# Six stages of a perceiver on one core: the first turns of each stage issued inside the last turns of the stage ahead

## The chip, the cores and the metric

The kernel runs on one core of a Trainium2 chip. Its engines are TensorE (PE; PEld is its weight load), VectorE (DVE), ScalarE (ACT), GpSimd (POOL) and SyncE (SP), which issues the transfers. The metric is the time of one execution on the device in microseconds (us). All times of traces are us from the first instruction of the profiled execution.

## What is computed

Two layers of a perceiver on x (64 batches, 32 tokens, 128 features) with a context of 257 tokens each. Every step adds its result to x, and reads the layer norm of x:

```
x = x + _L0_xattn_ref(_layernorm(x, axis=-1), ctx_1024, ctx_1024, ...)   # 16 heads of 8, 257 keys per batch
x = x + _L0_attn_ref(_layernorm(x, axis=-1), ...)                        # rotary self-attention, 32 keys
x = x + _L0_ffn_ref(_layernorm(x, axis=-1), ...)                         # soft mixture, 512 slots, gelu
x = x + _L1_xattn_ref(_layernorm(x, axis=-1), ctx_1024, ctx_1024, ...)
x = x + _L1_attn_ref(_layernorm(x, axis=-1), ...)                        # left/right comparison, threshold, softmax
x = x + _L1_ffn_ref(_layernorm(x, axis=-1), ...)                         # quantized gate, up and down products, silu
```

The soft mixture builds its slots per batch, as `slots = einsum('bsd,bset->betd', xn, dispatch)`, sends them through w1, gelu and w2 and combines them back. In the last step activations are rounded to 8 bits and weights to -1, 0, 1 with one scale each.

## The kernel before

**Tiling.** The 2048 rows of x lie in SBUF as G = 16 groups of 128 rows (`x_all`), four batches (BG = 4) in a group. All six stages run over the groups one after the other: `xattn` (layer 0), `self`, `moe`, `xattn` (layer 1), `cmp`, `ffn`. The seams between them are named A to E below: A is cross-attention to self-attention, B self-attention to mixture, C mixture to cross-attention of layer 1, D that to the comparison, E comparison to feed-forward.

**Who sets the order.** Nothing is scheduled by a tool. Each stage has one function per engine (`self_pe`, `self_act`, `self_dve`, `self_pool` and so on), which writes that engine's instructions in the order in which they run; every engine runs its own in that order and waits on semaphores. So an instruction that waits holds up all that stand behind it on its engine. A stage is software-pipelined: a turn `body(g, ...)` holds work of several groups. `over_groups` (L156) runs turns 0 to 16 of cross-attention, with turn 16 the drain of group 15. `pipeline` (L165) runs turns -lead to G+lag-1, the middle ones in a loop on registers; self-attention has lead 2 and lag 1, comparison 3 and 1, feed-forward 2 and 2. `moe_turns` (L1075) runs turns -4 to 16 without a loop. Only at the end of one stage's function does the next one's begin, on every engine.

**The steps that are spoken of below.** The layer norm is in three parts: `ln_stats` (VectorE, L212 and L214), `ln_pow` (Pool, L220 and L222) and `ln_apply` (VectorE, L230). In cross-attention a group is drained by `recip` (L490, VectorE), `rec_blocks` (L595, Pool), `rec_T` (PE L316, ScalarE L435), `pv` (L305, PE: the value product), `scale_out` (L510, VectorE), `own_heads` (L605 to L610, Pool), `project_out` (L322, PE) and `update` (L517, VectorE), which counts up `x_upd`. In self-attention PE projects q and k (L693) and v (L698), VectorE's `rotary` (L797) reads them, Pool's `blocks` (L842 to L850) builds the masked operands, PE makes the scores (L706), VectorE the maxima (L814), ScalarE the exp, VectorE the probabilities `s_p` (L826), PE their transposes (`turn_probs`), the value product (`values`, L723) and the output product (L731), and VectorE the update (L833). Pool's four mask products `wo_masked` (L864) are made at the start of that stage. The mixture norms once more in `norms` (L1135, L1137) and `rms` (L1142) with two operations of Pool between (L1261, L1263); PE transposes (`norm_T`, L968) and makes the logits (L973), VectorE takes the maxima per slot (`disp_max`, L1152); the slots go through `hidden` (L1011), gelu on ScalarE (L1109) and `combine` (L1020), and `ch_copy` (L1175), `turn_ch`, `chT_copy` and `project_out` (L1035) bring the result back. In the comparison, `left_right` (L1288, L1289) and `compare` (L1294) are PE's, `c_val` (L1341) and the 0/1 blocks `c_bd` (L1368) VectorE's.

**PSUM.** Eight banks of 512 floats a partition. Cross-attention has its scores in banks 0 to 3, keys and values in 4, transposes in 5 and 6, outputs in 7. Self-attention has scores in 0, q and k in 5, v and the output product side by side in 6. The feed-forward has gate and up products in 0 and 1, its transposes in 2 and 3.

The waits at the head of the mixture show how a stage starts:

```
pe.wait_ge(s["x_upd"], 2 * G)
pe.wait_ge(s["seT_sb"], 1)
pe.wait_ge(s["f_wmean"], 2)
moe_turns(body)
```

## Time and profile before

| what | value |
|---|---|
| median of three runs | 1020.0 us (1019.96 to 1021.62) |
| the profiled execution, its own time | 1017.24 us |
| its span, first to last instruction | 1015.4 us |
| mean granted clock of TensorE | 0.903 |
| busy: PE, DVE, ACT, POOL | 87%, 70%, 71%, 36% of the span |
| first update of the mixture's x and last | 418.9, 623.5 us |

The span is what the profile sees, 1.8 us less than the execution's own time. A busy PE is not PE at its peak, since its rows also hold waiting; read the busy shares as an average over six stages with different limits. The granted clock is 1.00 for 2.4 GHz and 0.50 for 1.2 GHz.

### The profile page before, as it was taken

What the parts mean: (1) busy time and instruction counts of PE and PEld (TensorE: products, weight loads), DVE (VectorE), ACT (ScalarE), POOL (GpSimd) and SP (SyncE); (2) the same over time, 40 slices, a digit from 0 to 9 for tenths busy, and PEclk for the clock granted to TensorE, in tenths of its full rate; (3) what the DMA queues carried; (4) which work ended last, traced back from release to release, by engine and by line L of the source; (5) the groups of instructions that cost most, each with busy time, mean ns of one, the idle gap of its engine ahead of it and who ended that gap; (6) DMA issues with size and microseconds to landing.
All of it is one profiled execution on the core that took longest, in us unless ns stands there. A gap on an engine that the chain in (4) does not pass through costs nothing. (4 is left out here: it accounts for less than half of the span.)

```text
span 1015.4 us, 27640 instructions
## 1 busy us (share of the span) xinstructions
PE 882.4 (87%) x8074; PEld 580.2 (57%) x8074; DVE 706.9 (70%) x1999; ACT 721.4 (71%) x2021; POOL 368.4 (36%) x756
## 2 busy tenths in 40 slices
PE   6999999998688857999999997999999999693443
PEld 4777777775577732444444434777777777351111
DVE  3788778777588846555555542777877787586886
ACT  4888888886254525898889874888888888233555
POOL 3455455443567621110111002445544553331110
PEclk9999999999699977999999998999999999655555
DMA  6111111110000000000000000111111110000000
GB/s 208 44 31 37 35 39 33 36 37 23 1 1 0 1 1 0 2 1 1 1 1 1 2 1 11 38 36 36 36 36 36 36 36 13 1 0 1 1 21 21
DMA packets 23523, 22.71 MB, mean 22 GB/s; under 512 B 2224, under 2 KB 22960, under 8 KB 23344
## 3 DMA queue, kind: packets, MB, share of 16 engines
q1 hardware_dynamic: 23472, 22.06, 7.2%
q8 instruction: 28, 0.46, 0.2%
q14 instruction: 23, 0.19, 0.1%
HBM read 21.00 MB, written 1.05 MB: 22 GB/s over the span
## 5 line engine op out<-in xcount | busy, mean ns | idle before, releaser
L422 ACT ACTIVATE probs<-scores_ps,neg_max 128x257 f32<-128x257 f32 x512 | 236.1, 474 | 28.4 <-DVE neg_max L483 28.1
L483 DVE TENSOR_REDUCE neg_max<-scores_ps 128x1 f32<-128x257 f32 x512 | 184.4, 417 | 44.2 <-PE scores_ps L283 43.9
L291 PE MATMUL bank<-cols_first,probs 128*128 128x128 f32 x1024 | 147.6, 276 | 0.8 <-DVE x_all L517 0.8
L220 POOL TENSOR_SCALAR veps<-mv 128x1 f32<-128x1 f32 x96 | 21.5, 224 | 324.3 <-DVE mv L214 324.1
L1109 ACT ACTIVATE probs<-scores_ps 128x512 f32<-128x512 f32 x205 | 111.5, 617 | 22.1 <-PE scores_ps L1011 17.8
L291 PEld LDWEIGHTS bank<-cols_first,probs 128*128 128x128 f32 x1024 | 115.7, 141 | 19.1 <-issue 16.5
L283 PE MATMUL scores_ps<-kT,q_bd 32*128 32x257 f32 x1024 | 111.4, 432 | 2.0
L422 ACT ACTIVATION_READ_ACCUMULATOR probs<-scores_ps,neg_max 128x1 f32 x512 | 104.2, 203 | 0.0
L605 POOL TENSOR_TENSOR oH<-oT 128x256 f32<-128x256 f32 x32 | 23.2, 725 | 194.2 <-DVE oT L510 194.2
L502 DVE COPY v_key<-bank 128x256 f32<-128x256 f32 x128 | 54.3, 425 | 48.4 <-PE bank L270 30.8
L1011 PE MATMUL scores_ps<-xw,disp 32*128 32x512 f32 x410 | 85.6, 651 | 0.0
L578 POOL TENSOR_TENSOR ctxT<-ctxT,cols_first 128x256 f32<-128x256 f32 x128 | 77.0, 612 | 10.4 <-DMA ctxT<-in_ctx_main 10.4
L283 PEld LDWEIGHTS scores_ps<-kT,q_bd 32*128 32x128 f32 x1024 | 58.1, 185 | 24.7 <-ACT probs L422 9.7
L1020 PE MATMUL bank<-probs,combT 128*32 128x512 f32 x512 | 65.2, 602 | 0.6 <-ACT probs L1109 0.6
L587 POOL TENSOR_TENSOR q_bd<-qT,cols_first 128x128 f32<-128x128 f32 x128 | 49.9, 402 | 24.1 <-PE scores_ps L283 12.2
L222 POOL TENSOR_TENSOR rstd<-veps,pow_half 128x1 f32<-128x1 f32 x96 | 55.4, 577 | 8.0
L1011 PE MATMUL bank<-xw,disp 32*128 32x512 f32 x102 | 57.4, 642 | 0.0
L495 DVE COPY pT<-bank 128x512 f32<-128x512 f32 x64 | 43.9, 687 | 5.5 <-PE bank L291 2.3
L1424 PE MATMUL scores_ps<-identb,f_xq 128*128 128x128 bf16 x16 | 4.6, 286 | 49.3 <-DVE f_xq L1506 49.3
L495 DVE COPY pT_odd<-bank 128x512 f32<-128x512 f32 x64 | 43.9, 685 | 4.4 <-PE bank L291 2.2
L415 ACT ACTIVATE kT<-bank,cols_first 128x256 f32<-128x256 f32 x64 | 30.4, 474 | 20.8 <-DVE v_key L502 20.4
L268 PE MATMUL bank<-ctxT,cols_first 128*128 128x256 f32 x128 | 43.0, 419 | 1.8 <-ACT kT L415 1.8
(209 smaller groups left out, 1966.0 us busy)
## 6 DMA issues: line engine op xcount, KB each, us to landing
ctxT<-in_ctx_main SPq DMA_DIRECT2D x128, 128.0 KB, 2.0
cols_last<-in_cols_last SPq DMA_DIRECT2D x1, 1057.5 KB, 9.5
x_all<-in_x SPq DMA_DIRECT2D x1, 960.0 KB, 7.3
cols_moe<-in_cols_moe SPq DMA_DIRECT2D x1, 769.0 KB, 7.8
cols_self<-in_cols_self SPq DMA_DIRECT2D x1, 646.0 KB, 8.4
out_x<-x_all SPq DMA_DIRECT2D x1, 512.0 KB, 3.0
out_x<-x_all SPq DMA_DIRECT2D x1, 384.0 KB, 2.6
cols_first<-in_cols_first SPq DMA_DIRECT2D x1, 371.5 KB, 3.0
```

Of the source, the lines that this page charges most:

```text
L222: pool.tensor_tensor(rstd[:], veps[:], pow_half[:], ALU.pow).then_inc(s["ln_rstd"], 1)
L283: pe.matmul(bank[c][:, 0:KM + 1], q_bd[own, b].rearrange("p h q -> p (h q)"), kT[own, b, :], start=True, stop=True).then_inc(s["s_mm"], 1)
L291: mm = pe.transpose(PTB[k][:, (c % 2 * KB + kb) * P:(c % 2 * KB + kb + 1) * P], probs[:, b, c, kb * P:(kb + 1) * P], ident[:])
L422: nc.scalar.activation(probs[:, b, c, :], bank[c][:, 0:KM + 1], ACT.Exp, bias=neg_max[:, b, c:c + 1], scale=1.0, accum_out=row_sum[:, b, c ...
L483: dve.tensor_reduce(neg_max[:, b, c:c + 1], bank[c][:, 0:KM + 1], AX.X, ALU.max, negate=True).then_inc(s["mx_sb"], 1)
L495: dve.tensor_copy(probsT[b % 2][:, 0:NC // 2].rearrange("p c k q -> p (c k q)"), ONE[:, :]).then_inc(s["pt0_sb"], 1)
L502: dve.tensor_copy(v_key[:, b].rearrange("p k d -> p (k d)"), KVB[:, KM:KM + KB * D]).then_inc(s["v_sb"], 1)
L578: pool.tensor_tensor(ctxT[:, b, :], ctxT[:, b, :], ctx_last[:, bass.ds(BG * g + b, 1)].broadcast_to([P, KM]), ALU.subtract).then_inc(ctx_d ...
L587: pool.tensor_tensor(q_bd[:, b], qT[:, b * S:(b + 1) * S].unsqueeze(1).broadcast_to([P, HC, S]), head_mask[:].unsqueeze(2).broadcast_to([P ...
L1011: pe.matmul(RING[n % len(RING)][:, :], disp[own, g % 2, k * P:(k + 1) * P], xw[own, g % 2], start=True, stop=True).then_inc(s["m_h_mm"], 1)
L1020: mm = pe.matmul(bank[7][32 * b:32 * b + 32, :], combT[:, g % 2, k, 32 * b:32 * b + 32], h_act[:, k % 2, b], start=(k == 0), stop=(k == NK ...
L1109: nc.scalar.activation(h_act[:, k % 2, b], RING[n % len(RING)][:, :], ACT.Gelu).then_inc(s["m_h"], 1)
```

## The change

Each stage's function takes a turn (or, in cross-attention, a part) as argument, and the stage ahead calls it from its last turns on each engine:

- A: in turn 15 and 16 of cross-attention stand the norm of groups 0 and 1, in turn 16 turns -2 and -1 of self-attention on PE and ScalarE, `self_rotary` of group 0 on VectorE and, behind `own_heads`, `self_blocks` of group 0 on Pool. The mask products (`out_masks`) move into turn 15 of Pool.
- B: turns 14, 15 and 16 of self-attention hold turns -4, -3 and -2 of the mixture.
- C: turn 15 of the mixture holds the vl product, norm, transpose, query projection and first key/value product of layer 1 (the parts "x", "q" and "kv"); turn 16 the second ("kv1").
- D: turn 16 of cross-attention holds turns -2 and -1 of the comparison, turn 15 its first norm.
- E: turns 14, 15 and 16 of the comparison hold turns -2, -1 and 0 of the feed-forward.
- Banks: self-attention's q and k go to bank 1, v to 3, the output product stays in 6; vl goes to bank 5; the feed-forward's gate and up products go to 5 and 6, its first transpose to 7. The last output product of the mixture goes to bank 6.

`self_rotary`, `self_blocks`, `out_masks`, `moe_norm` and `cmp_ln_apply` are functions with the instructions that stood in the stage's own functions before (`moe_norm` is `ln_pow` and the operations of L1261 and L1263).

The diff, cut to its core (a line with @@ names the function):

```
-        def pipeline(eng, body, lead, lag):
+        def pipeline(eng, body, lead, lag, turn=None, placed=0):
...
+            if turn is not None:
+                apart(turn)
+                return
...
-            for g in range(-lead, first):
+            for g in range(placed - lead, first):
...
@@ xattn_pe, turns 15 and 16
+                if l == 0 and not cur:
+                    self_pe(pe, -2)
+                if l and not cur:
+                    cmp_pe(pe, -2)
...
                 if prev:
                     pv(g - 1, 3)
+                if l == 0 and not cur:
+                    self_pe(pe, -1)
+                    slots_and_sums_pe(pe)
+                if l and not cur:
+                    cmp_pe(pe, -1)
...
@@ xattn_pool
                     rec_blocks(g - 1)
+                    if l == 0 and not cur:
+                        ln_pow(pool, 1, 1)
+                    if l and not cur:
+                        cmp_pool(pool, -2)
                     own_heads(g - 1)
+                    if l and not cur:
+                        cmp_pool(pool, -1)
...
                     slot_rms(pool)
+                    ln_pow(pool, 1, 0)
+                    out_masks(pool)
...
+                if l == 0 and not cur:
+                    self_blocks(pool, 0)
...
-        QKB, VOB, PB = bank[5], bank[6], bank[7]
+        QKB, VB, OB, PB = bank[1], bank[3], bank[6], bank[7]
...
@@ self_pe
             def project_v(g):
-                at_least(pe, "x_upd", G + g - 2)
-                pe.matmul(VOB[:, 0:D], xnT[:], w_s["wv"][:], start=True, stop=True).then_inc(s["s_v_mm"], 1)
+                at_least(pe, "s_v_sb", g)
+                pe.matmul(VB[:, 0:D], xnT[:], w_s["wv"][:], start=True, stop=True).then_inc(s["s_v_mm"], 1)
...
+                if isinstance(g, int) and g >= G - 2:
+                    moe_pe(pe, g - G - 2)
...
@@ self_dve, behind s_p of the turn
+                if isinstance(g, int) and g >= G - 2:
+                    moe_dve(dve, g - G - 2)
                 if near(-1):
                     dve.wait_ge(s["s_out_mm"], g)
                     dve.wait_ge(s["xb_ready"], G + g)
...
@@ self_pool
                 if near(-1):
                     add_bias(pool, 1, g - 1, r_s["bo"])
+                if isinstance(g, int) and g >= G - 2:
+                    moe_norm(pool, g - G + 2)
                 if near(1):
-                    blocks(g + 1)
+                    self_blocks(pool, g + 1)
...
@@ moe_pe, hidden of group 0, slot 0
+                    if g == 0:
+                        pe.wait_ge(s["x_upd"], 2 * G)
+                        pe.wait_ge(s["f_wmean"], 2)
...
@@ moe_pe, turns 15 (last) and 16
+                if last:
+                    xattn_pe(pe, 1, "x")
...
+                if last:
+                    xattn_pe(pe, 1, "q")
...
+                if g == G:
+                    xattn_pe(pe, 1, "kv1")
                 if prev:
                     project_out(g - 1)
...
                     combine(g, 2)
+                if last:
+                    xattn_pe(pe, 1, "kv")
+                if now:
                     combine(g, 3)
...
@@ moe_act
-                    for k in range(1, NK):
-                        gelu(g, k)
+                    gelu(g, 1)
+                if g == G - 1:
+                    xattn_act(act, 1, "x")
+                if near(0):
+                    gelu(g, 2)
+                if g == G - 1:
+                    xattn_act(act, 1, "q")
+                if near(0):
+                    gelu(g, 3)
...
@@ cmp_pe; cmp_act, cmp_dve, cmp_pool alike
+                if isinstance(g, int) and g >= G - 2:
+                    ffn_pe(pe, g - G)
+
+            pipeline(pe, body, 3, 1, turn, 3)
```

**Pool at seam B**, from the bias of group 13 in turn 14 of self-attention (`s_kT` to `s_kbd_sb` are the blocks of group 15, `xb` is a bias row, `m_rn_sb` belongs to the mixture's norm). Before:

```order
L239 TENSOR_TENSOR xb<-x_all,row_rest 128x128
L842 TENSOR_TENSOR s_kT<-qk_rot 128x128
L843 TENSOR_TENSOR s_qT<-qk_rot 128x128
L846 TENSOR_TENSOR s_qbd_sb<-s_qT,cols_first 128x512
L850 TENSOR_TENSOR s_kbd_sb<-s_kT,cols_self 128x512
L239 TENSOR_TENSOR xb<-x_all,row_rest 128x128 x2
```

and now:

```order
L243 TENSOR_TENSOR xb<-x_all,row_rest 128x128
L224 TENSOR_SCALAR veps<-mv 128x1
L226 TENSOR_TENSOR rstd<-veps,pow_half 128x1
L1396 TENSOR_SCALAR m_cl<-m_ss_sb 128x1
L1398 TENSOR_TENSOR m_rn_sb<-m_cl,pow_half 128x1
L927 TENSOR_TENSOR s_kT<-qk_rot 128x128
L928 TENSOR_TENSOR s_qT<-qk_rot 128x128
L931 TENSOR_TENSOR s_qbd_sb<-s_qT,cols_first 128x512
L935 TENSOR_TENSOR s_kbd_sb<-s_kT,cols_self 128x512
L243 TENSOR_TENSOR xb<-x_all,row_rest 128x128
```

The four operations of the mixture's norm of group 0 stand ahead of the blocks of group 15.

**PE at seam C**, from the output product of mixture group 14 in turn 15 (`w2` lies in `cols_moe`, `combT` is the combine operand; the rows with `cols_last` are layer 1's). Before:

```order
L1035 MATMUL bank<-cols_moe,chT 128x128 x4
L1020 MATMUL bank<-probs,combT 32x512 x8
L1028 MATMUL bank<-cols_first,ch 128x128 x4
L1035 MATMUL bank<-cols_moe,chT 128x128 x4
L385 MATMUL bank<-cols_first,cols_last 128x64
L254 MATMUL bank<-cols_first,xn 128x128
L260 MATMUL bank<-xnT,cols_last 128x128
L268 MATMUL bank<-ctxT,cols_last 128x256
L270 MATMUL bank<-cols_last,ctxT 128x128 x2
L268 MATMUL bank<-ctxT,cols_last 128x256
L270 MATMUL bank<-cols_last,ctxT 128x128 x2
L283 MATMUL scores_ps<-kT,q_bd 128x257 x4
```

and now:

```order
L1142 MATMUL bank<-cols_moe,chT 128x128 x4
L1124 MATMUL bank<-probs,combT 32x512 x4
L272 MATMUL bank<-ctxT,cols_last 128x256
L274 MATMUL bank<-cols_last,ctxT 128x128 x2
L1124 MATMUL bank<-probs,combT 32x512 x4
L1135 MATMUL bank<-cols_first,ch 128x128 x4
L272 MATMUL bank<-ctxT,cols_last 128x256
L274 MATMUL bank<-cols_last,ctxT 128x128 x2
L1142 MATMUL bank<-cols_moe,chT 128x128 x4
L287 MATMUL scores_ps<-kT,q_bd 128x257 x4
```

The first key/value product stands inside the combine products of group 15, the second ahead of the last output product, and the scores follow that directly; vl, transpose and query projection have moved further up.

**PE at seam D**, from the transposes of the reciprocals of group 15 (`rec_b`) to the first comparison. Before:

```order
L316 MATMUL bank<-cols_first,rec_b 128x128 x4
L305 MATMUL bank<-pT_odd,v_key 32x128 x8
L322 MATMUL bank<-cols_last,oS 128x128
L1283 MATMUL bank<-cols_first,xn 128x128
L1288 MATMUL scores_ps<-xnT,cols_last 32x128
L1289 MATMUL scores_ps<-xnT,cols_last 32x128
L1283 MATMUL bank<-cols_first,xn 128x128
L1294 MATMUL scores_ps<-c_lr_sb 32x32 x4
```

and now:

```order
L320 MATMUL bank<-cols_first,rec_b 128x128 x4
L1422 MATMUL bank<-cols_first,xn 128x128
L1427 MATMUL scores_ps<-xnT,cols_last 32x128
L1428 MATMUL scores_ps<-xnT,cols_last 32x128
L309 MATMUL bank<-pT_odd,v_key 32x128 x8
L1422 MATMUL bank<-cols_first,xn 128x128
L1433 MATMUL scores_ps<-c_lr_sb 32x32 x4
L1427 MATMUL scores_ps<-xnT,cols_last 32x128
L1428 MATMUL scores_ps<-xnT,cols_last 32x128
L326 MATMUL bank<-cols_last,oS 128x128
```

Transpose and left/right products of group 0 stand ahead of the last value product, those of group 1 ahead of the last output product.

## Rows read from the trace of the kernel before

**Rows 1.** Windows view, PE: stretch, length, busy (instructions), granted clock, DMA share, GB/s.

```profile
250.00:256.00 6.00, 1.70 (x22) 0.94 0.00 0
354.00:366.00 12.00, 7.43 (x103) 1.00 0.00 0
368.00:380.00 12.00, 6.13 (x11) 0.50 0.01 2
623.80:628.20 4.40, 2.45 (x11) 0.90 0.00 0
```

**Rows 2.** Timeline, seam A: start, length, engine, line, operation, output and inputs, [idle before].

```profile
251.70 0.65 PE L305 MATMUL bank<-pT_odd,v_key 128*32 128x128 f32 x16 [1.21 <-issue]
...
254.87 1.47 POOL L864 TENSOR_TENSOR wo_masked<-cols_self,cols_first 128x128 f32<-128x128 f32 x4
...
259.04 2.07 PE L693 MATMUL bank<-xnT,cols_self 128*128 128x128 f32 x8 [0.66 <-ACT xnT L763]
...
261.15 1.13 DVE L797 SCALAR_TENSOR_TENSOR qk_rot<-bank,cols_self 128x128 f32<-128x128 f32 x4 [2.83 <-PE bank L693]
...
266.07 1.91 PE L706 MATMUL scores_ps<-s_kbd_sb,s_qbd_sb 128*128 128x128 f32 x8
```

**Rows 3.** Timeline, self-attention's last turns.

```profile
352.68 0.46 POOL L842 TENSOR_TENSOR s_kT<-qk_rot 128x128 f32<-128x128 f32 x1 [1.24 <-PE scores_ps L706]
...
354.65 1.04 POOL L850 TENSOR_TENSOR s_kbd_sb<-s_kT,cols_self 128x512 f32<-128x512 f32 x1
...
357.01 1.05 PE L706 MATMUL scores_ps<-s_kbd_sb,s_qbd_sb 128*128 128x128 f32 x8
...
358.10 0.69 DVE L814 TENSOR_REDUCE s_negmax<-scores_ps 128x16 f32<-128x512 f32 x1 [1.44 <-PE scores_ps L706]
...
366.36 0.29 DVE L833 TENSOR_TENSOR x_all<-bank,xb 128x128 f32<-128x128 f32 x1 [4.17 <-PE bank L731]
```

**Rows 4.** Timeline, the mixture's first turns.

```profile
366.56 0.28 DVE L212 BATCH_NORM_STATS2 stats<-x_all 128x6 f32<-128x128 f32 x1
...
369.64 0.57 POOL L1263 TENSOR_TENSOR m_rn_sb<-m_cl,pow_half 128x1 f32<-128x1 f32 x1
...
371.67 2.04 PE L973 MATMUL bank<-seT,xrT 128*128 128x512 f32 x2 [0.55 <-ACT xrT L1083]
...
375.55 0.69 DVE L1152 TENSOR_REDUCE d_max<-bank 128x16 f32<-128x512 f32 x1 [0.16 <-PE bank L979]
```

**Rows 5.** Source view of the mixture's update: durations min/median/max in ns, first and last start.

```profile
L1200 DVE SCALAR_TENSOR_TENSOR x_all<-bank,c_rec_sb,x_all x16: 350/351/352, 418.9 to 623.5; 128x128 f32<-128x128 f32 x16
```

**Rows 6.** Timeline, seam C.

```profile
619.94 0.69 DVE L1175 COPY ch<-bank 128x512 f32<-128x512 f32 x1 [1.53 <-PE bank L1020]
...
631.23 1.24 PE L283 MATMUL scores_ps<-kT,q_bd 32*128 32x257 f32 x8
...
632.35 1.28 ACT L422 ACT_TABLE_LOAD   x1
...
633.64 0.48 ACT L422 ACTIVATE probs<-scores_ps,neg_max 128x257 f32<-128x257 f32 x1
```

**Rows 7.** Timeline, seam D.

```profile
872.08 0.29 DVE L517 TENSOR_TENSOR x_all<-bank,xb 128x128 f32<-128x128 f32 x1 [2.75 <-PE bank L322]
...
875.69 0.63 PE L1289 MATMUL scores_ps<-xnT,cols_last 128*32 128x128 f32 x2
...
878.67 0.19 DVE L1341 TENSOR_SCALAR c_val_sb<-scores_ps 128x32 f32<-128x32 f32 x1
```

**Rows 8.** Timeline, seam E.

```profile
918.19 0.29 DVE L1368 TENSOR_TENSOR c_bd_sb<-c_gT_sb,cols_self 128x128 f32<-128x128 f32 x1
...
919.79 0.28 DVE L212 BATCH_NORM_STATS2 stats<-x_all 128x6 f32<-128x128 f32 x1
...
921.42 0.35 DVE L230 TENSOR_SCALAR xn<-x_all,mv,rstd 128x128 f32<-128x128 f32 x1 [1.07 <-POOL rstd L222]
921.68 0.29 DVE L212 BATCH_NORM_STATS2 stats<-x_all 128x6 f32<-128x128 f32 x1
```

More of the change, by code:

```diff
@@ L344, in body @@
                     pe.wait_ge(s["pt1_sb"], n)
+                    if l and not prev:
+                        pe.wait_ge(s["x_upd"], G * ph)
                     turn(g, 0, 1)
@@ L541, in body @@
                     scale_out(g - 1)
+                if l == 0 and not cur:
+                    self_rotary(dve, 0)
+                    ln_apply(dve, 1, 1)
+                if l and not cur:
+                    cmp_ln_apply(dve, 1)
                 if cur:
@@ L546, in body @@
                     weight_sums(dve)
+                    ln_stats(dve, 1, 0)
+                if l and cur and not more:
+                    ln_stats(dve, 4, 0)
                 if far:
@@ L552, in body @@
                     maxes(g, 3, (0, 1))
+                if l and not cur:
+                    ln_stats(dve, 4, 2)
                 if prev:
                     update(g - 1)
+                if l and not cur:
+                    cmp_ln_apply(dve, 2)
                 if cur:
@@ L562, in body @@
                 if spare:
+                    ln_apply(dve, 1, 0)
                     slot_scale(dve)
-            ln_stats(dve, ph, 0)
-            ln_apply(dve, ph, 0)
-            v_copy(0, 0)
-            v_copy(0, 1)
+                if l and cur and not more:
+                    ln_apply(dve, 4, 0)
+            if part == "kv":
+                v_copy(0, 0)
+                return
+            if part == "kv1":
+                v_copy(0, 1)
+                return
             over_groups(dve, body)
@@ L635, in body @@
                     slot_rms(pool)
+                    ln_pow(pool, 1, 0)
+                    out_masks(pool)
+                if l and cur and not more:
+                    ln_pow(pool, 4, 0)
+                if l == 0 and not cur:
+                    self_blocks(pool, 0)
             if l == 0:
@@ L1034, in project_out @@
                 for j in range(KH):
-                    mm = pe.matmul(KVB[:, 0:D], chT[:, j, :], w2[:, j, :], start=(j == 0), stop=(j == KH - 1))
+                    mm = pe.matmul(out_bank(g)[:, 0:D], chT[:, j, :], w2[:, j, :], start=(j == 0), stop=(j == KH - 1))
                 mm.then_inc(s["m_out_mm"], 1)
             def body(g, near):
-                now, nxt, prev = near(0), near(1), near(-1)
+                now, nxt, prev, last = near(0), near(1), near(-1), g == G - 1
                 if now:
@@ L1208, in body @@
             def body(g, near):
-                nxt, prev = near(1), near(-1)
+                nxt, prev, last = near(1), near(-1), g == G - 1
+                if last:
+                    ln_stats(dve, 3, 0)
+                if g == G:
+                    xattn_dve(dve, 1, "kv")
                 if nxt:
@@ L1213, in body @@
                     ch_copy(g - 1)
+                if last:
+                    ln_apply(dve, 3, 0)
                 if nxt:
@@ L1588, in _ @@
         def _(dve):
-            xattn_dve(dve, 0)
+            ln_stats(dve, 0, 0)
+            ln_apply(dve, 0, 0)
+            for part in ("kv", "kv1", "rest"):
+                xattn_dve(dve, 0, part)
             self_dve(dve)
```

322 lines of the change are left out of this document (198 added, 124 removed).

## The prediction

> **What bounds the kernel now.** I read the timeline over the five seams between the six stages, then the waits that end last in each, then the granted clock in short stretches. Inside a stage the turns overlap and the order of their work is not changed, so a middle turn should cost what it costs now. What can move is a seam: the last turn of a stage drains alone, and the first turns of the next one fill alone. The number to read at each seam is the distance between the last row of the drain and the first row at which the new stage runs at its own pace: 13.7 us at seam A (cross-attention to self-attention, end of the last value product 252.35 to the first scores 266.07) [rows 2]; 9.2 us at B (self to mixture, 366.36 to 375.55) [rows 3, 4]; 13.7 us at C (mixture to cross-attention, 619.94 to 633.64) [rows 6]; 6.6 us at D (872.08 to 878.67) [rows 7]; 3.2 us at E, from the end of the last 0/1 blocks to the feed-forward's norm of group 1 (918.48 to 921.68, less than the others since most of the fill comes behind it) [rows 8]. TensorE's clock belongs to the reading: with 1.70 us busy in the 6 us of the drain at A it falls from 2.4 to 1.2 GHz, and the first scores take 1.91 us, against 1.05 us for the same eight at full clock [rows 1 to 3].
>
> **Start of the program.** The copy of vl now waits for the transpose of xn as well. It is one operation like the 0.28 us one in [rows 8] at most, 0 at least. I take +0.1 us.
>
> **Seam A.** Removed: the four mask products (1.47 us) from the place where the weight product waits for them; they go into turn 15, with ln_pow(1,0), ahead of the reciprocal blocks rec_blocks(15) of the drain, so the drain's value product comes later: 0 to 2.3 us (the masks plus about 0.8 for one pow pair), I take 1.5, end at 253.85. Moved: transposes, project(0), rotary(0) and the blocks of group 0 into the drain. Path after: project(0) 1.04 us at full clock (half of the 2.07 in [rows 2]), rotary 1.13 [rows 2], blocks 3.0 (352.68 to 355.69) [rows 3], hops 0.4: ready at 259.4. PE is not free then: turn_x(1), the slot transposes, project_out(15) and project(1) are queued ahead of scores(0), which makes 260.2. Gain 266.07 - 260.2 = 5.9 us; the scores themselves give another 0.86 (1.91 against 1.05), and about one more turn that ran at half clock gives 1.9 (0.86, and 1.03 for the projections): 8.7 in all. If the clock falls here as before, every PE piece on that path doubles, scores(0) comes at 262.4 and the gain is 3.7. The drain of self-attention, 7.43 us busy of 12, keeps 1.00 [rows 1]; I count about 6 us busy of the 10 us after 251, near to that, so I take **-7.0** (bounds -3.7 and -8.7).
>
> **Seam B.** This seam I read as a loss. Pool's row order is now: xb, moe_norm(0) (four small operations), and only then the blocks of group 15. moe_norm(0) needs ln_stats(2,0), which VectorE has behind s_p(14). Now those blocks run from 352.68 to 355.69, beside the softmax of group 14, and scores(15) follows at 357.01 when s_p(14) and its transposes are done [rows 3]. Afterwards: s_p(14) ends at about 356.4, the chain ln_stats, pow, norm, square, pow takes 3.65 us (366.56 to 369.64+0.57) [rows 4], blocks 3.01: scores(15) starts at 363.1, 6.05 us late. Queued behind it on PE are values(14), project_out(14) and the transposes of group 15; VectorE's max(15) waits for it. PE is empty for six us, so I let it fall to half clock: max(15) at 365.1 against 358.10, +7.0. The last output product, now followed by the update at 366.36, ends 7.0 later, plus 0.8 (turn_probs(15) sits behind the transpose of xr(0)), plus 1.6 for values and output product at half clock: 375.9. logits(0) follows at once, 4.3 us later than now (371.67), and disp_max(0) 4.0 us later than 375.55 after allowing for the three norms that are done already [rows 3, 4]. At full clock the same sum gives +1.0. I take **+4.0**, the row of 368 to 380 with clock 0.50 being the nearest [rows 1]. Bounds: -4.8 (rival 1) to +5. The Trainium skill, page "TensorE: Matmul & The Clock Gate", Part 1, says that the throttled clock is the default and that activity releases it; by it the hole costs the clock, while a clock that stayed would make this term +1 and the total 3 us better. The trace agrees: 0.94 over 250 to 256, then the 1.91 us scores.
>
> **Seam C.** The vl product, the transpose, the query projection and the first key/value product of layer 1 now stand inside mixture turn 15: 2.45 us of PE, the row of 623.8 to 628.2 [rows 1]. That turn alternates PE and ScalarE with no slack to speak of, so all of it is added (bounds 1.0, what ScalarE gets, and 2.7): the copy of ch starts at 622.35, not 619.94. From there to the last update 3.5 us (to 623.5) [rows 5, 6], plus 0.3 for kv(0,1), which hides beside VectorE's copy of chT. scores(0,0) starts as the output product ends, 626.15, against 631.23: -5.1. Then the first exp: now 2.41 us after the scores' start, since they run at half clock and ScalarE's table load of 1.28 us stands before it (632.35 to 633.63) [rows 6]. Afterwards the load runs from about 626.05, beside scores and max, and the first exp comes at 627.35: **-6.3**. Turn 0 of cross-attention is paced by ScalarE's exps, so the clock adds little behind that. Bounds -4 and -8. The Trainium skill, page "ScalarE: Activation LUTs", section "What ACT_TABLE_LOAD costs", puts a drain of about 1.38 us on top of a 1.28 us load; by that this term would be -7.7. The row shows the load alone, with the exp 0.01 us behind it, and the sum goes by the row.
>
> **Seam D.** LN statistics and apply of groups 0 to 2, the transposes, left_right and compare move into the drain. Costs there: left_right(0) and ScalarE's copy stand ahead of the last value product; pairs of 0.63 us at half clock [rows 7], with the copy about 1.5 us; left_right(1) ahead of the last output product, 0.3: update(15) at 873.9, not 872.08. Behind it only ln_apply(2) and ln_stats(3) stand, 1.1 us, ahead of c_val(0): 875.0 against 878.67. **-3.7** (bounds -2.2 and -5).
>
> **Seam E.** Turn -2 of the feed-forward puts cast, statistics, the wait for Pool and ln_apply on VectorE between c_bd(14) and c_val(15): 0.2 + 1.98 (919.79 to 921.42+0.35) [rows 8] = 2.2 us, in turns that are one serial chain, so all on the path. c_bd(15) ends at 918.48 + 2.2 = 920.7 and turn -1 starts there, against 921.68: **-1.0** (bounds +0.5 and -2).
>
> **Other banks.** Separate banks for v and for the output product take away one wait of project_v for the update two groups back. It is not late in a middle turn: 0, both ends within 0.05 us a turn, 0.7 us in 14 turns.
>
> **Sum.** 0.1 - 7.0 + 4.0 - 6.3 - 3.7 - 1.0 = -13.9 us. The profiled execution took 1017.24 us (span 1015.4), so it becomes 1003.3; the median of the three runs is 1020.0, 2.8 above it, and I forecast against that: **1006 us**.
>
> **Rivals.** 1. *Seam B overlaps as the others do* (12%). If Pool's wait were short, max(15) would come 0.8 late, logits(0) at about 368.8 and disp_max(0) at 370.8: B is -4.8 in place of +4, total -22.7, 997 us. For: the same edit gains at four seams. Against: the order of Pool's rows.
> 2. *The clock falls at every seam* (20%). A gives 3.7, C 4.8, D 2.7, E 0.6, B costs 4.6: total -7.1, 1013 us. For: it falls at all seams now [rows 1]. Against: the filled seams hold more PE work.
> 3. *Slower* (4%). The hole at B leaves PE at half clock into the mixture turns. One such turn lasts 13.6 us ((623.5 - 418.9)/15) [rows 5] and is PE's nearly throughout; a whole turn at half clock costs up to 13.6 more. From one whole turn the gain is gone, with two it is 1020 + 13 = 1033 us. Against: PE is dense in these turns and would have to stay throttled for all that.
> 4. *The fill is given back later* (6%): gains at A and C vanish in the first turns, which have other limits; total -1 to -4, 1018 us.
> The forecast keeps 58%.
>
> **Numbers.** 80% of the chance lies in 998 to 1014: the forecast with its bounds (1001 to 1010), most of rival 2 and the near side of rival 1. A measurement of this kernel can tell 0.2%, 2 us: faster by more 0.93, within 0.03, slower by more 0.04.
>
> **What would show it.** Pool's blocks of group 15 about 6 to 7 us after VectorE's max(14), with PE empty before scores(15): B right; blocks right behind s_p(14): B wrong. Clock 1.00 from 252 to 262: A's size right. The exp table load beside the scores of group 0, and a longer mixture turn 15 (by about 2.4 us): C. Middle turns of any stage longer by 0.1 us or more would make the whole forecast wrong, as would a half clock that lasts beyond the first mixture turn.

## The result, and the profile after

The changed kernel takes 1003.4 us in the median (1002.6 to 1004.9), the kernel before 1020.0 in the same set: ratio 0.984, 95% interval 0.982 to 0.986. A second set gave 1002.3 against 1019.5, ratio 0.982 (0.980 to 0.985). The profiled execution took 1002.9 us with a span of 1001.1, against 1017.24 and 1015.4.

To see where the 14.3 us of span went I took the start of the same row in both traces, its **offset** (after minus before), at the x updates of every stage. Inside a stage the offset is flat: +1.60 us at cross-attention's third update and +1.52 at its fourteenth, -5.58 and -5.56 at self-attention's first and twelfth, -0.90 and -0.89 in the mixture at 418.9 and 592.0 of before. So no middle turn became longer, and each seam has one number, the step between two flat stretches:

| term | summed | measured |
|---|---|---|
| start | +0.1 | +1.5 |
| A | -7.0 | -7.1 |
| B | +4.0 | +4.7 |
| C | -6.3 | -6.9 |
| D | -3.7 | -5.0 |
| E | -1.0 | -1.6 |
| sum | -13.9 | -14.4 |

A, C and E rest on these steps in the traces; only B and D were also undone by an edit (below).

**Seam A**, timeline of the changed kernel (start, length, engine, line, operation, idle before); it answers to [rows 2]:

```profile
250.17 1.47 POOL L942 TENSOR_TENSOR wo_masked<-cols_self,cols_first 128x128 f32<-128x128 f32 x4
...
255.15 1.08 PE L309 MATMUL bank<-pT_odd,v_key 128*32 128x128 f32 x16 [1.10 <-issue]
256.16 2.08 PE L772 MATMUL scores_ps<-xnT,cols_self 128*128 128x128 f32 x8
...
258.27 1.13 DVE L881 SCALAR_TENSOR_TENSOR qk_rot<-scores_ps,cols_self 128x128 f32<-128x128 f32 x4 [1.29 <-PE scores_ps L772]
...
262.58 1.13 PE L785 MATMUL scores_ps<-s_kbd_sb,s_qbd_sb 128*128 128x128 f32 x8 [0.23 <-issue]
```

The scores come 3.5 us earlier than in [rows 2] in spite of the later start, and at full clock (1.13 us for 1.91); the rest of the 7.1 is won in the two turns behind them, which ran at full clock as well (262 to 274 us was granted 1.00). But project(0) took 2.08 us, not the 1.04 of the sum, and the value product ended at 256.23, not at 253.85. The windows view (stretch, length, busy of PE, PEld, DVE, ACT and POOL with counts, granted clock, DMA share, GB/s) has the clock at 0.79 there:

```profile
254.00:262.00 8.00, 5.46 (x45) 4.80 (x45) 3.07 (x10) 2.78 (x9) 4.16 (x8) 0.79 0.00 0
```

**Seam B**, which answers to [rows 3, 4]:

```profile
350.20 0.69 DVE L911 TENSOR_TENSOR s_p_sb<-s_e,s_rec_sb 128x512 f32<-128x512 f32 x1
...
353.59 0.57 POOL L1398 TENSOR_TENSOR m_rn_sb<-m_cl,pow_half 128x1 f32<-128x1 f32 x1
...
354.13 0.45 POOL L927 TENSOR_TENSOR s_kT<-qk_rot 128x128 f32<-128x128 f32 x1
...
356.08 1.04 POOL L935 TENSOR_TENSOR s_kbd_sb<-s_kT,cols_self 128x512 f32<-128x512 f32 x1
...
357.22 2.05 PE L785 MATMUL scores_ps<-s_kbd_sb,s_qbd_sb 128*128 128x128 f32 x8 [5.61 <-issue]
...
359.31 0.69 DVE L899 TENSOR_REDUCE s_negmax<-scores_ps 128x16 f32<-128x512 f32 x1 [5.98 <-PE scores_ps L785]
...
371.26 1.91 PE L1074 MATMUL bank<-seT,xrT 128*128 128x512 f32 x2
...
375.00 0.69 DVE L1280 TENSOR_REDUCE d_max<-bank 128x16 f32<-128x512 f32 x1 [0.29 <-PE bank L1080]
```

Here is the hole in its full length. `s_p(14)` ends at 350.9; then come statistics, two pows, norm and square for the mixture (to 354.2), and only then Pool's blocks of group 15 (354.13 to 357.12); scores(15) follow 0.1 us behind, after 5.61 us in which PE stood idle, and take 2.05 us in place of 1.05. max(15) stood 358.10 - 5.57 = 352.53 if the seam had kept the stage's offset; it stands at 359.31, 6.8 us later (summed: 7.0). The blocks begin 7.1 us behind max(14), which starts at 347.01 in this trace, as the prediction wanted to see it. disp_max(0) stands at 375.00 against 375.55.

**Seams C and D**, which answer to [rows 6] and [rows 7]:

```profile
620.74 0.69 DVE L1303 COPY ch<-bank 128x512 f32<-128x512 f32 x1 [0.60 <-PE bank L1124]
...
624.14 1.28 ACT L447 ACT_TABLE_LOAD   x1
624.14 0.71 PE L287 MATMUL scores_ps<-kT,q_bd 32*128 32x257 f32 x8
...
625.43 0.48 ACT L447 ACTIVATE probs<-scores_ps,neg_max 128x257 f32<-128x257 f32 x1
```

The table load starts with the scores, as summed, and the first exp 0.01 us behind its end.

The kernel before, where the last value product had to wait 1.21 us for ScalarE's copies:

```profile
867.93 0.65 PE L305 MATMUL bank<-pT_odd,v_key 128*32 128x128 f32 x16 [1.21 <-issue]
```

and the changed kernel:

```profile
860.26 0.41 PE L1427 MATMUL scores_ps<-xnT,cols_last 128*32 128x128 f32 x2 [1.22 <-ACT xnT L1461]
...
860.51 0.31 PE L309 MATMUL bank<-pT_odd,v_key 128*32 128x128 f32 x3
...
860.64 0.68 PE L309 MATMUL bank<-pT_odd,v_key 128*32 128x128 f32 x13
...
864.92 0.29 DVE L560 TENSOR_TENSOR x_all<-bank,xb 128x128 f32<-128x128 f32 x1 [2.09 <-PE bank L326]
...
865.86 0.19 DVE L1488 TENSOR_SCALAR c_val_sb<-scores_ps 128x32 f32<-128x32 f32 x1
```

Between the starts of the last update of cross-attention and of the comparison's first `c_val` lie 0.94 us, in place of 6.6.

**Seam E**, which answers to [rows 8]; the first row is `c_bd` of group 14, the second `c_val` of group 15, the last the norm of group 1:

```profile
903.42 0.29 DVE L1514 TENSOR_TENSOR c_bd_sb<-c_gT_sb,cols_self 128x128 f32<-128x128 f32 x1
...
905.84 0.18 DVE L1488 TENSOR_SCALAR c_val_sb<-scores_ps 128x32 f32<-128x32 f32 x1
...
907.63 0.28 DVE L216 BATCH_NORM_STATS2 stats<-x_all 128x6 f32<-128x128 f32 x1
```

### The profile page after: what moved, and what is told of

It is laid out like the page before. It is cut to its first block and busy times, and to the rows that moved or that the text cites. A ratio compares the mean times of both kernels' runs of the same rounds, so it can differ in the third digit from the quotient of the medians.

```text
span 1001.1 us, 27644 instructions
## 1 busy us (share of the span) xinstructions
PE 876.3 (88%) x8072; PEld 576.6 (58%) x8074; DVE 706.9 (71%) x1999; ACT 721.3 (72%) x2021; POOL 367.0 (37%) x756
## 3 DMA queue, kind: packets, MB, share of 16 engines
HBM read 21.00 MB, written 1.05 MB: 22 GB/s over the span
## 5 line engine op out<-in xcount | busy, mean ns | idle before, releaser
L1575 PE MATMUL bank<-identb,f_xq 128*128 128x128 bf16 x16 | 4.6, 287 | 49.6 <-DVE f_xq L1657 49.6
L440 ACT ACTIVATE kT<-bank,cols_last 128x256 f32<-128x256 f32 x64 | 30.4, 475 | 20.5 <-DVE v_key L545 20.2
```

Source lines behind the costliest of these rows:

```text
L440: nc.scalar.activation(kT[:, b, 0:KM], KVB[:, 0:KM], ACT.Identity, bias=b_x[l]["bk"][:, 0:1], scale=1.0).then_inc(s["kT_sb"], 1)
```

## Experiments

Each kernel is the changed one with a small edit, if nothing else is said. Measured terms are again offsets against the one trace of before, each from one trace; medians are of 5 to 6 runs (10 for the kernel before), and 0.2 to 0.3% (2 to 3 us) is the half width of their intervals. The changed kernel itself has two medians, 1003.4 and 1002.3 us.

### Seam B: the order on Pool

```
-                if isinstance(g, int) and g >= G - 2:
-                    moe_norm(pool, g - G + 2)
                 if near(1):
                     self_blocks(pool, g + 1)
+                if isinstance(g, int) and g >= G - 2:
+                    moe_norm(pool, g - G + 2)
```

> The changed kernel with one edit: in self-attention's turn 14 on Pool the blocks of group 15 stand ahead of the norm of the mixture's group 0, not behind it. Theory 1 (Pool's order makes the hole at seam B): scores(15) no longer waits for VectorE's statistics behind s_p(14); max(15) comes about 1 us behind where the kernel before has it (relative to the stage's start), PE's idle time of 5.6 us ahead of scores(15) shrinks under 1 us, and B turns from +4.7 to about -4.8 us: 9.5 us under the changed kernel, 994 us. Theory 2 (the hole is VectorE's: the statistics and norms of groups 0 and 1 now stand between s_p and the maxima, whatever Pool does): less than 2 us, 1002 us. Theory 3 (the norm of group 0, now 3 us later, is itself the path to logits(0)): the gain is cut to 5 to 6 us, 998 us.

Measured: 996.5 us (992.4 to 998.3), ratio 0.975 (0.972 to 0.978); B is -1.4 in place of +4.7. Timeline of this kernel:

```profile
351.82 1.92 PE L785 MATMUL scores_ps<-s_kbd_sb,s_qbd_sb 128*128 128x128 f32 x8
...
353.77 0.69 DVE L899 TENSOR_REDUCE s_negmax<-scores_ps 128x16 f32<-128x512 f32 x1
...
359.17 0.45 PE L1066 MATMUL bank<-cols_first,xr 128*128 128x128 f32 x1 [1.84 <-DVE xr L1270]
359.41 1.06 PE L793 MATMUL bank<-cols_first,s_p_sb 128*128 128x128 f32 x4
...
365.65 1.91 PE L1074 MATMUL bank<-seT,xrT 128*128 128x512 f32 x2
```

Theory 2 falls: the hole is gone, with scores(15) right behind turn_probs(14) and max(15) 0.9 us behind the stage's offset (358.10 - 5.22 = 352.88). So it was Pool's order. But 6.1 us came back and not 9.5; the time lies between theories 1 and 3. What was left: scores(15), both value products, the last output product and the logits ran at half clock, turn_probs(15) stood behind the transpose of xr(0), and the logits behind the output product. The next edit takes up the last two.

### Seam B: the order on PE

This kernel has the edit above and that of seam A below. On PE the transpose of xr(0) stands behind turn_probs(15), and the logits of group 0 ahead of self-attention's last output product:

```
                 if near(-1):
                     turn_probs(g - 1)
+                if isinstance(g, int) and g == G:
+                    moe_pe(pe, -3)
...
-                    project_out(g - 1)
+                    if isinstance(g, int) and g == G:
+                        moe_pe(pe, -2, lambda: project_out(G - 1))
+                    else:
+                        project_out(g - 1)
```

> As the kernel with both edits of Pool, and on PE the transpose of xr(0) behind turn_probs(15), not ahead of it, and the logits of group 0 ahead of self-attention's last output product. It asks what keeps seam B from the -4.8 us that rival 1 of the prediction gave it. Theory 1 (PE's queue: in the trace with the blocks ahead turn_probs(15) waits 0.7 us behind that transpose, and logits(0) stands 1.6 us behind its input, held up by the output product at half clock): 2.0 to 2.5 us faster than the kernel with both edits, 990 us. Theory 2 (the granted clock alone: scores, values and both products at 1.2 GHz): same as the kernel with both edits, 992.5 us.

Measured: 990.7 us (989.4 to 991.6), ratio 0.971 (0.969 to 0.973), against 993.3 for the same without the queue's edit; B is -4.9 in place of -1.3. Its timeline:

```profile
349.86 1.06 PE L786 MATMUL scores_ps<-s_kbd_sb,s_qbd_sb 128*128 128x128 f32 x8
...
355.51 0.66 PE L794 MATMUL bank<-cols_first,s_p_sb 128*128 128x128 f32 x4 [1.72 <-DVE s_p_sb L917]
...
359.27 2.04 PE L1080 MATMUL bank<-seT,xrT 128*128 128x512 f32 x2 [1.05 <-ACT xrT L1204]
361.11 1.91 PE L811 MATMUL bank<-wo_masked,oT 128*128 128x128 f32 x8
```

The logits now run ahead of the output product, though both still at half clock. The size is near the -4.8 that rival 1 gave for a seam that overlaps "as the others do"; the rival left out that the order of two engines, not one, stood against it. But not all of the 3.6 us between -1.3 and -4.9 is the order's: scores(15), which stand ahead of the moved products, took 1.92 us in both traces that have Pool's swap without this edit, and 1.06 here, so about 0.9 is the clock. The rest, 2.7, agrees with the medians' difference of 2.6 us, whose intervals overlap.

### Seam B: wait or clock

Five products of 128x512 into bank 2 on PE, between turn_probs(14) and scores(15):

```
+                if isinstance(g, int) and g == G - 1:
+                    for _k in range(5):
+                        pe.matmul(bank[2][:, :], ident[:], slots[:].rearrange("p k d -> p (k d)"), start=True, stop=True)
                 if near(0):
                     scores(g)
```

> The changed kernel with five products of 128x512 into an unused bank on PE between turn_probs(14) and scores(15), in the 5.6 us in which PE stands empty at seam B; their results are not read. It tells the wait from the clock. Theory 1 (the hole costs about 6 us of waiting on Pool, but 3 us of B come from the half clock that follows, as the sum of B had it: +1 at full clock, +4 at half): the granted clock stays near 1.00 through 362, scores(15) takes about 1.05 us in place of 2.05, output product and logits about half their time, and the kernel is 3 us faster, 1000.4 us. Theory 2 (the clock would have come back anyway, or the pieces on the path are ScalarE's and VectorE's): under 1 us, 1003 us. If the five products last longer than the hole, scores(15) is late by what is over: up to 1 us slower.

Measured: 999.7 us (999.1 to 1004.0), ratio 0.980 (0.977 to 0.982); B +1.9 in place of +4.7. The timeline:

```profile
351.29 4.45 PE L823 MATMUL scores_ps<-cols_moe,cols_first 128*128 128x512 f32 x10
...
357.06 1.13 PE L785 MATMUL scores_ps<-s_kbd_sb,s_qbd_sb 128*128 128x128 f32 x8 [1.31 <-issue]
...
358.23 0.69 DVE L902 TENSOR_REDUCE s_negmax<-scores_ps 128x16 f32<-128x512 f32 x1 [5.06 <-PE scores_ps L785]
```

The scores start where they did, since Pool is as late as before, but take 1.13 us and not 2.05, and all products up to 363 run at full clock. So 2.8 us of B's loss were half clock that the hole brought (summed: +4 against +1). The 1.9 left are not all waiting on Pool, since the last output product and the logits still ran at half clock here (2.08 and 1.92 us). The Trainium skill, page "TensorE: Matmul & The Clock Gate", Part 1, has activity release the throttled clock. The traces agree: with the added products 354 to 358 was granted 1.00, without them 0.50 (the first row is this kernel's, the second the changed kernel's):

```profile
354.00:358.00 4.00, 2.69 (x13) 1.41 (x11) 0.00 (x0) 0.00 (x0) 3.30 (x5) 1.00 0.01 2
...
354.00:358.00 4.00, 0.78 (x4) 0.81 (x5) 0.00 (x0) 0.00 (x0) 3.46 (x6) 0.50 0.01 2
```

### Seam B undone

The mixture's turns -4 to -2 stand behind self-attention again; PE's part of the edit, the other engines alike:

```
-                if isinstance(g, int) and g >= G - 2:
-                    moe_pe(pe, g - G - 2)
...
-            for g in range(-1, G + 1) if turn is None else (turn,):
+            for g in range(-4, G + 1) if turn is None else (turn,):
```

> The changed kernel with seam B undone: the mixture's turns -4 to -2 stand behind self-attention's last turn again, as in the kernel before; all else is as changed. Theory 1 (B costs 4.7 us): 4.7 us faster than the changed kernel, 998.7 us, with scores(15) of self-attention at the kernel before's distance from max(14). Theory 2 (the offsets of 4.7 us between the two traces come from elsewhere, from the banks or from the clock in these turns): 1003 us. Rival of size (the drain at B without overlap leaves PE idle and at half clock longer than in the kernel before): between, 1001 us.

Measured: 1000.3 us (999.9 to 1002.4), ratio 0.980 (0.977 to 0.982): 3.1 us under the changed kernel's first median, 1.9 under its second, where 4.7 was expected. The trace says why: here B is +1.8 against the trace of before, with no edit at B, as 362 to 366 was granted 0.50 and not 1.00 ([rows 1] has 1.00 to 366):

```profile
362.00:366.00 4.00, 2.08 (x8) 1.78 (x8) 0.68 (x3) 0.00 (x0) 0.53 (x2) 0.50 0.00 0
```

Against this neighbour the overlap at B costs 4.7 - 1.8 = 2.9 in the first trace. Over the five traces with the changed kernel's order at B it is +2.4 to +5.1 (the +2.4 is in the trace of the next experiment), against +1.8 here and 0.0 and -0.1 in the two traces of the kernel before. So the overlap cost time in every trace, but how much hangs on the clock on both sides; by the medians it lies at the edge of what they tell.

### Seam A: the masks

```
+                if l == 0 and cur and not more:
+                    slot_rms(pool)
+                    out_masks(pool)
                 if cur:
                     add_bias(pool, ph, g, r_x[l]["bo"])
...
                 if l == 0 and cur and not more:
-                    slot_rms(pool)
                     ln_pow(pool, 1, 0)
-                    out_masks(pool)
```

> The changed kernel with Pool's slot norm and the four mask products put ahead of the bias add of turn 15, into the 3.4 us in which Pool waits for the update of group 14 (243.9 to 247.3). Theory 1 (masks and slot norm hold up pow(1,0), ln_apply(1,0), the reciprocal blocks of group 15 and with them the drain's last value product): ln_apply(1,0) comes at 248.6 and not 250.24, the value product 1.5 us earlier, scores(0) of self-attention 1.5 us earlier: 1002 us. Theory 2 (the path into self-attention's first scores runs over PE's queue, not over Pool): no change, 1003.4. If the slot norm waits longer than Pool was idle, the update of turn 14 gets its bias late: 0.5 us slower at most.

Measured: 999.4 us (998.4 to 1000.2), ratio 0.979 (0.976 to 0.981); A -8.8 in place of -7.1. That is 4.0 us under the changed kernel's first median and 2.9 under its second, where 1.4 was expected. Timeline of this kernel:

```profile
248.45 0.35 DVE L234 TENSOR_SCALAR xn<-x_all,mv,rstd 128x128 f32<-128x128 f32 x1 [0.28 <-POOL rstd L226]
...
249.82 1.07 POOL L659 TENSOR_TENSOR rec_b<-row_rec,cols_first 128x512 f32<-128x512 f32 x1 [1.41 <-DVE row_rec L533]
...
253.44 0.64 PE L309 MATMUL bank<-pT_odd,v_key 128*32 128x128 f32 x16 [1.10 <-issue]
254.01 1.16 PE L773 MATMUL scores_ps<-xnT,cols_self 128*128 128x128 f32 x8
...
355.20 2.05 PE L786 MATMUL scores_ps<-s_kbd_sb,s_qbd_sb 128*128 128x128 f32 x8 [5.39 <-issue]
...
367.28 1.16 PE L811 MATMUL bank<-wo_masked,oT 128*128 128x128 f32 x8 [0.71 <-ACT oT L857]
368.27 1.02 PE L1075 MATMUL bank<-seT,xrT 128*128 128x512 f32 x2
```

ln_apply comes 1.8 us and the value product 1.7 us earlier, and project(0) ran at full clock. PE's idle time ahead of the reciprocals' transposes fell from 2.39 to 0.43 us. The granted clock of 254 to 262 us, in this order: the second trace of the changed kernel, the kernel with Pool's swap, B undone, this kernel:

```profile
254.00:262.00 8.00, 5.83 (x38) 5.19 (x39) 2.64 (x8) 2.64 (x9) 4.41 (x7) 0.51 0.00 0
...
254.00:262.00 8.00, 6.59 (x32) 6.30 (x32) 3.52 (x14) 2.01 (x6) 5.30 (x9) 0.50 0.00 0
...
254.00:262.00 8.00, 6.59 (x42) 5.91 (x42) 3.10 (x10) 2.01 (x6) 4.61 (x8) 0.50 0.00 0
...
254.00:262.00 8.00, 5.13 (x42) 4.39 (x38) 5.67 (x18) 2.01 (x6) 6.15 (x12) 1.00 0.00 0
```

The first three run the same instructions up to and through A as the first trace of the changed kernel, which had 0.79 and A = -7.1; they had 0.51, 0.50, 0.50 and A = -4.7, -4.0, -3.2. Two more with the same instructions (the five products at B, and D undone) had 0.79 again and A = -7.1 both times. So A's size goes with the clock, and the clock differs from one execution to the next. In all four traces with the masks early this stretch had 0.88 to 1.00 and A is -7.3 to -8.8: the masks' gain at A is 1.7 us in this pair of traces and more where the other kernel met the low clock.

But A is less than half of what this trace gained. B, where nothing was edited, is +2.4 in it and not +4.7: the wait is there as before (5.39 us idle, scores(15) 2.05), but the last output product and the logits ran at full clock, 1.16 and 1.02 us in place of 2.07 and 1.91. No edit accounts for these 2.3 us. So the clock moves B too from one execution to the next, and one trace doesn't show how much of the median's 4 us is the masks'.

### Seam A: work put in for the clock

Four products of 128x512 in PE's idle stretches at A (`fill(pe, n)` issues n of them):

```
                     turn(g - 1, 3, 1)
+                    if l == 0 and not cur:
+                        pe.wait_ge(s["w_rest"], 16 * NW_REST)
+                        fill(pe, 2)
                     rec_T(g - 1)
                 if l == 0 and not cur:
                     self_pe(pe, -2)
+                    fill(pe, 1)
...
+                if isinstance(g, int) and g == -1:
+                    fill(pe, 1)
                 if near(2):
                     turn_x(g + 2)
```

> The changed kernel with four products of 128x512 into a bank that is free then, on PE in its idle stretches of seam A (two ahead of rec_T(15), one ahead of the last value product, one ahead of turn_x(1)); their results are not read. The first part of the program, up to seam A, was the same in five traces, yet A gave -7.1, -7.1, -4.0 and -3.2 us, with the granted clock of 258 to 262 us at 0.94, 0.96, 0.50 and 0.50. Theory 1 (whether the clock falls at A decides between these two values, and work on PE holds it): clock 1.00 through 262, A at -7 to -8.7 us, median 2 us below the changed kernel, 1001.5 us, with less spread. Theory 2 (the work put in does not hold the clock, or delays what is queued behind it): A near -3.5, 1004 to 1006 us.

Measured: 1003.0 us (999.9 to 1004.3), ratio 0.983 (0.980 to 0.985). The clock held through 262 us but not behind, and A was -6.3:

```profile
254.00:262.00 8.00, 6.56 (x54) 4.57 (x54) 3.74 (x14) 3.26 (x9) 5.19 (x10) 1.00 0.00 0
262.00:274.00 12.00, 9.50 (x74) 8.46 (x75) 8.23 (x23) 4.39 (x13) 7.71 (x13) 0.72 0.01 1
```

```profile
262.00 1.13 PE L793 MATMUL scores_ps<-s_kbd_sb,s_qbd_sb 128*128 128x128 f32 x8 [0.62 <-issue]
...
265.46 2.08 PE L780 MATMUL scores_ps<-xnT,cols_self 128*128 128x128 f32 x8 [1.95 <-ACT xnT L856]
```

Theory 1 holds up to the first scores and not beyond. Measured from each trace's own start (+2.1 here), scores(0) came 1.1 us earlier than in the changed kernel. But from 262 to 274 us the clock was 0.72 and not 1.00, the next projection took 2.08 us and not 1.16, and by the first update the lead was gone. The median is no better. The four traces with the masks early show the same later fall: 0.88 to 1.00 over 254 to 262 us, 0.72 to 0.86 over 262 to 274.

### Both edits of Pool

The diff of Pool's swap and that of the masks, together.

> The changed kernel with both earlier edits: on Pool the blocks of group 15 ahead of the mixture's first norm, and slot norm with mask products ahead of the bias add of turn 15. Theory 1 (two separate waits at two seams, so the gains add): 6.9 + 4.0 us under the changed kernel's 1003.4, 992.5 us; seam B -1.3 us or better against the kernel before, A at or below -7. Theory 2 (part of what each gained was the level at which TensorE's clock happened to stand at seams A and B, not the edit): 995 to 998 us, with B or A of this profile off by 2 us or more from the single edits.

Measured: 993.3 us (988.3 to 994.8), ratio 0.973 (0.970 to 0.975), B -1.3 and A -8.2. The medians' gains, 6.9 and 4.0 us, come to 10.1 together: they add within the intervals.

### Seam D undone

The comparison's norms and turns -3 to -1 stand behind cross-attention's last turn again; VectorE, Pool and ScalarE as PE:

```
-                if l and not cur:
-                    cmp_pe(pe, -2)
...
-            pipeline(pe, body, 3, 1, turn, 3)
+            pipeline(pe, body, 3, 1, turn, 0)
```

> The changed kernel with seam D undone: the comparison's norms and its turns -3 to -1 stand behind the last turn of cross-attention again. Theory 1 (D gains the 5.0 us that the two traces show, more than the 3.7 summed, because the copies and products put into the drain run at full clock beside ScalarE's and VectorE's work and delay the last update by 0.6 us, not by 1.8): 5.0 us slower than the changed kernel, 1008.4 us, and the update of group 15 stands at the same offset as that of group 14. Theory 2 (what D gains is given back at E, whose fill is limited by the same chain): 1005 us.

Measured: 1008.5 us (1006.8 to 1009.8), ratio 0.989 (0.986 to 0.991), 5.1 us over the changed kernel. In its trace D is -0.1, and E -1.4 as ever. Theory 1 holds. That the median meets it to a tenth is luck, as its interval is 2 to 3 us wide to either side and the changed kernel's second median would make it 6.2.

### How far a kernel repeats itself

The kernel before and the changed kernel once more, each with a trace:

> The kernel before once more, with a profile of its own. Eight traces whose first part is the same code stood between -1.2 and +2.9 us at the updates of the first stage against the one trace of the kernel before. Theory 1 (that spread is no property of the edits: the granted clock in the idle stretches of the first fill and of the seams differs from one execution to the next): this trace too is off the first by 0.5 us or more at the start or at A or B, with other clocks there, and by 0.3 us or less at C, D and E; its median is 1020 us. Theory 2 (the kernel before repeats itself, only the changed order makes the spread): offsets within 0.3 us everywhere.

> The changed kernel once more, on the same chip as the others of this set, for a second profile and a second median. Theory 1 (spread by the clock in start, A and B): median 1003 us within 1.5, C, D and E again near -6.9 to -7.4, -5.0 and -1.5 us, while start, A and B may differ by 1 to 4 us each from the first trace. Theory 2 (each kernel has its own fixed pattern): all six terms within 0.3 us of the first trace.

Measured, with the first traces beside them:

| trace | start | A | B | C | D | E |
|---|---|---|---|---|---|---|
| changed, first | +1.5 | -7.1 | +4.7 | -6.9 | -5.0 | -1.6 |
| changed, second | +1.1 | -4.7 | +4.8 | -7.5 | -5.0 | -1.4 |
| before, second | +0.2 | +0.7 | -0.1 | 0.0 | 0.0 | 0.0 |

The second set has 1002.3 us for the changed kernel (1000.3 to 1004.6) and 1018.6 for the kernel before (1016.5 to 1025.0). The changed kernel does as theory 1 says at A. The kernel before repeated itself far better, off by 0.7 us at A alone; yet its ten executions range over 8.4 us, the changed kernel's five over 4.3. The spread goes with the mean granted clock of the execution: 0.901 in the five up to 1017.9 us, 0.895 at 1020.1 and 1021.6, 0.892 at 1025.0. Where in the kernel it lies, two traces don't show.

### The start

The kernel with both orders and the masks, and vl in layer 0 in bank 2, so that its copy doesn't wait for the transpose:

```
-pe.matmul(ONE[:, P:P + NB], W["wv"][:], ctx_last[:], ...)
+pe.matmul(ONE[:, P:P + NB] if l else bank[2][:, 0:NB], W["wv"][:], ctx_last[:], ...)
...
-                act.wait_ge(s["ln_ps"], TURNS[ph] + 1)
                 if l:
+                    act.wait_ge(s["ln_ps"], TURNS[ph] + 1)
```

> As the kernel with both edits of Pool and PE's new queue order, and in layer 0 the vl product goes to a bank of its own, so that its copy no longer waits for the transpose of xn. Theory 1 (the wait costs what one copy takes, about 0.25 us, and is taken up before the first update): 990.5 us, same as without this edit. Theory 2 (the wait shifts the fill so that the clock falls at about 24 us, 1.5 us): 989 us, and clock 1.00 from 20 to 28 us.

Measured: 990.7 us (989.7 to 992.0), ratio 0.972 (0.969 to 0.974): no different from the kernel without it. Its start was -1.7 with clock 1.00 from 20 to 28, as theory 2 has it, but three traces without the edit had that clock too, and starts of -0.2, -0.5 and -1.2. Over the ten traces with the changed kernel's first part the start lies between -1.2 and +2.9. So the median does not show that the wait costs anything, and the clock at 20 to 28 us (0.87 and 0.71 in two stretches of 4 us, first trace) goes with the start: the four traces at 1.00, this one among them, have -1.7 to -0.2, the seven below it +1.1 to +2.9. What decides on that clock was not found. Whether the wait is worth some tenths is open, since this start lies 0.5 us ahead of the best of the other three.

## Why the prediction was right or wrong

**Start** (+0.1, measured +1.5). Missed. The sum left out that the granted clock of the first fill can fall in one execution and stay in another. That the 1.5 belongs to the change is not shown, since the spread over traces of the same code is larger than the term; both traces of the kernel before had 1.00 there. The copy's own wait was not isolated.

**A** (-7.0, measured -7.1). The size came out, but not by the steps given. The value product, "end at 253.85", ended at 256.23: 1.5 of that is the start, 0.4 its own half clock, and 0.5 the masks and pow, which cost more than the 1.5 taken. project(0) ran at half clock, and 252 to 262 had 0.83, not the 1.00 that was to show A's size right. The reading that clock decides between -3.7 and -8.7 was right, and the runs fill just that interval (-3.2 to -7.1, and -8.8 with the masks early). The step that failed is the choice of one level from a count of PE's busy time: the same instructions got either. That -7.0 was met so closely by the first trace is luck; the second had -4.7. Rival 2's mechanism is thus real at A, in part of the executions.

**B** (+4.0, measured +4.7). Right in its mechanism: Pool's order makes the hole, 6.8 us at max(15), and the clock adds at least 2.8. The added 0.8 for turn_probs(15) behind the transpose was real as well. Its pieces add to 375.8, not to the 375.9 written. Rival 1's -4.8 is about what the seam is worth with both queues put right and scores(15) at full clock. The term has a spread like A's: +4.5 to +5.1 in four traces of this order and +2.4 in a fifth.

**C** (-6.3, measured -6.9 and -7.5). The mechanism was right, the table load hides beside the scores. Mis-sized is "2.45 us of PE, all of it is added": the copy of ch came at 620.74, which is 619.94 less the 0.9 of the stage plus 1.7, so turn 15 grew by 1.7, not 2.4. From that copy to the scores it took 3.4 us, not 3.8. Both put the first exp 7.3 us earlier, of which the turns behind gave 0.4 back in this trace. The page of the Trainium skill on tables, "ScalarE: Activation LUTs", "What ACT_TABLE_LOAD costs", would have made this term -7.7; the rows show no drain behind the 1.28 us load, and the larger gain has these other causes.

**D** (-3.7, measured -5.0, and 5.1 by its undoing). Mis-sized is the 1.8 us by which update(15) should be late: its offset moved from -7.80 to -7.16, 0.6 us. The last value product started 0.4 us late, not 1.5 (860.51, against 867.93 less 7.80): it had waited 1.21 us for ScalarE in the kernel before too, and the new copy and left_right(0) lie mostly in that wait. The half-clock pairs of 0.63 us that I had taken are a smaller part of the miss; 856 to 862 was granted 1.00.

**E** (-1.0, measured -1.6). The 2.2 us that go between `c_bd`(14) and `c_val`(15) were right (903.42 to 905.84, against 916.22 to 916.43 before). The norm of group 1 came 1.25 us earlier (907.63 + 12.80 against 921.68); the other 0.3 was won in the turns behind, and in which step was not traced. Inside its bounds.

**Other banks** (0) and **middle turns** (unchanged): as summed.

**The median.** Forecast 1006, measured 1003.4. The sum was 0.5 us short; the rest comes from adding the 2.8 us by which the profiled execution of before lay under its median. That of the changed kernel lay only 0.5 under its own: one execution's distance to its median did not carry over. Rivals 3 and 4 did not occur: the clock came back in the first mixture turns as before (0.84 over 382 to 386 us, 0.87 before), and the gains at A and C were not given back in the turns behind them, but for the 0.4 at C. Rival 2's "it falls at all seams now" is not so at E: from D on (869.7 us before, 862.6 after) the clock is 0.50 to the end of either kernel, so it had no level to lose there.

## What to carry to other kernels

When the first turns of a stage are put into the last turns of another, read every queue that they pass: a small step with a late input, set ahead of a large step that is ready, cost 6.1 us at one seam here, and two like orders on PE some 2.7 more. Reorderings with no work removed (Pool at A, Pool and PE at B) made the changed kernel some 12 us faster still, 990.7 us. Put small preparations into an engine's idle stretch (Pool's 3.4 us ahead of the bias), not ahead of what the drain waits for. Give a term that hangs on the clock in a thin stretch as two values, and read offsets of flat stretches beside the medians, from more than one trace: one offset can hold 2 us that the clock gave by chance.

## What was not expected of the hardware

The granted clock in the thin stretches is not fixed by the instructions: with the same code it was 0.79, 0.51, 0.50 and 0.50 over 254 to 262 us, and the seam moved with it between -7.1 and -3.2 us. At B, where the order was not touched, one trace got back 2.3 us in the same way. Added products kept the full level at B through 363 us and gave 2.8 us; at A they kept it through 262, it fell behind that, and the time gained nothing. Seams D and E were the same to 0.2 us in every trace that kept their edits, and C to 0.6.
